# Masked attention of a two-layer decoder: one set of scores, GpSimd divides, TensorE transposes

## The edit

`stage_narrow` goes, and `stage_turned` with the mask "after" takes its place. It works on 32 pairs of heads. The scores are made once, queries on the partitions, in two buffers of two banks. VectorE takes the maxima; ScalarE takes the exponents, four instructions of 256 columns to a pair, each with its row sums; VectorE inverts the sums, and GpSimd multiplies each head's 512 columns by its two inverses, spread along the rows. TensorE transposes three of the four blocks of each head (the fourth is masked whole), VectorE moves them from PSUM to SBUF and multiplies them by the mask in the same instruction, and TensorE multiplies by the values. The result alternates between two banks, and ScalarE copies it out.

```diff
@@ new function, before stage_project_resident @@
+def blocks_of(mask):
...
+    return dict(cols=512, q=((0, 0, 2), (1, 256, 2)), turned=((0, 1, 0), (1, 1, 128), (0, 0, 256)),
+                weigh=((1, 0, 256, 0), (0, 256, 128, 0)))
+def stage_turned(nc, k, name, rows, D, scale, mask, q, kk, val, out, home=None):
+    G = P // rows
+    PG = G // 2
+    NS = B * H // G
+    NP = NS * PG
+    RP, RT = 4, 6
+    lay = blocks_of(mask)
+    W = lay["cols"]
+    at_q = {qt: (c, n * P) for qt, c, n in lay["q"]}
+    TW = len(lay["turned"]) * P
+    by_act = [u for u in range(2 * NP) if (u % 4 == 0 if mask == "causal" else u % 2 == 0 and mask is None)]
+    by_vec = [u for u in range(2 * NP) if u not in by_act]
+    (scores, maxed, negmax, exped, inverted, scaled, turned, moved_a, moved_v, weighed, stored) = (k.sems[n] for n in (
+        "scores", "scores_read", "negmax", "exp_done", "inverted", "divided", "st_ready", "act", "vec", "probs_used",
+        "out_read"))
+    def head(u):
+        i, h = divmod(u, 2)
+        s, p = divmod(i, PG)
+        b, j = divmod(s, B * H // G // B)
+        g = 2 * p + h
+        return b, j, g, rows * g
+    def mover(u):
+        if u in by_act:
+            return moved_a.s, moved_a.at(by_act.index(u) + 1)
+        return moved_v.s, moved_v.at(by_vec.index(u) + 1)
+    with ExitStack() as ctx:
+        def sb(n, shape, dtype=F32):
+            return ctx.enter_context(nc.sbuf_tensor(name + "_" + n, shape, dtype))
+        home = sb("prob", [P, RP * 2 * W]) if home is None else home
+        prob = home[:, 0:RP * 2 * W].rearrange("p (r h c) -> p r h c", r=RP, h=2)
+        pt = sb("pt", [P, RT, TW])
+        mx = sb("mx", [P, 2, 2, 2])
+        negm = sb("negm", [P, 2, 2, 2])
+        sums = sb("sums", [P, 2, 2, 2])
+        inv = sb("inv", [P, 2, 2, 2])
+        kept = sb("kept", [P, TW]) if mask == "after" else None
+        with nc.Block() as block:
+            @block.scalar
+            def _(a):
+                a.preload_act_table_set(EXP_LN)
+            if mask == "after":
+                @block.vector
+                def _(v):
+                    v.memset(kept[:, 0:P], 1.0)
+                    v.tensor_copy(kept[:, P:3 * P].rearrange("p (n c) -> p n c", n=2),
+                                  k.keep_kq[:, :].unsqueeze(1).broadcast_to([P, 2, P]))
+        with nc.Block() as block:
+            @block.tensor
+            def _(pe):
+                def plain_scores(i):
+                    if i > 1:
+                        pe.wait_ge(exped.s, exped.at(i - 1))
...
+                    for qt, c, n in lay["q"]:
+                        for h in range(2):
+                            b, j, g, r = head(2 * i + h)
+                            qs = q[r:r + D, j, b * N + qt * P:b * N + (qt + 1) * P]
+                            bank = k.ps[:, 2 * (i % 2) + h, :]
+                            ins = pe.matmul(bank[:, c:c + n * P], qs, kk[r:r + D, j, b * N:b * N + n * P],
+                                            start=(mask != "causal"), stop=True, skip_group_check=True)
+                    ins.then_inc(scores.s, 1)
+                def turn(i):
+                    pe.wait_ge(scaled.s, scaled.at(i + 1))
+                    for h in range(2):
+                        u = 2 * i + h
+                        if u > 1:
+                            pe.wait_ge(*mover(u - 2))
+                        for qt, t, c in lay["turned"]:
+                            c0 = at_q[qt][0] + t * P
+                            ins = pe.transpose(k.ps[:, 4 + h, c:c + P], prob[:, i % RP, h, c0:c0 + P], k.ident[:, :])
+                        ins.then_inc(turned.s, 1)
+                def weigh(i):
+                    s, p = divmod(i, PG)
+                    if p == 0 and s > 1:
+                        pe.wait_ge(stored.s, stored.at(s - 1))
+                    for h in range(2):
+                        pe.wait_ge(*mover(2 * i + h))
+                    for n, (t, c, w, o) in enumerate(lay["weigh"]):
+                        for h in range(2):
+                            b, j, g, r = head(2 * i + h)
+                            ins = pe.matmul(k.ps[r:r + rows, 6 + s % 2, o:o + w], val(b, t, j, g),
+                                            pt[:, (2 * i + h) % RT, c:c + w], start=(n == 0), stop=(n == 1),
+                                            skip_group_check=True)
+                    ins.then_inc(weighed.s, 1)
+                for i in range(NP + 4):
+                    if i < NP:
+                        plain_scores(i)
+                    if 0 <= i - 3 < NP:
+                        turn(i - 3)
+                    if 0 <= i - 4 < NP:
+                        weigh(i - 4)
+            @block.vector
+            def _(v):
+                def maxima(i):
+                    v.wait_ge(scores.s, scores.at(i + 1))
+                    banks = k.ps[:, 2 * (i % 2):2 * (i % 2) + 2, :]
...
+                        ins = v.tensor_reduce(mx[:, i % 2, :, :], banks.rearrange("p h (q n) -> p h q n", q=2), AX.X,
+                                              ALU.max)
+                    ins.then_inc(maxed.s, 1)
+                    v.wait_ge(maxed.s, maxed.at(i + 1))
+                    v.tensor_scalar(negm[:, i % 2, :, :], mx[:, i % 2, :, :], -scale, None, ALU.mult).then_inc(negmax.s, 1)
+                def move(u):
+                    if u >= RT:
+                        v.wait_ge(weighed.s, weighed.at((u - RT) // 2 + 1))
+                    v.wait_ge(turned.s, turned.at(u + 1))
+                    bank = k.ps[:, 4 + u % 2, 0:TW]
+                    if mask == "after":
+                        v.tensor_tensor(pt[:, u % RT, :], bank, kept[:, :], ALU.mult).then_inc(moved_v.s, 1)
+                    else:
+                        v.tensor_copy(pt[:, u % RT, :], bank).then_inc(moved_v.s, 1)
+                def invert(i):
+                    v.wait_ge(exped.s, exped.at(i + 1))
+                    if i > 1:
+                        v.wait_ge(scaled.s, scaled.at(i - 1))
+                    v.reciprocal(inv[:, i % 2, :, :], sums[:, i % 2, :, :]).then_inc(inverted.s, 1)
...
+                for i in range(NP + 5):
+                    if 0 <= i - 5 < NP and (i - 5) % PG == PG - 1 and mask != "after":
+                        store((i - 5) // PG)
+                    if i < NP:
+                        maxima(i)
+                    for u in (2 * i - 6, 2 * i - 5):
+                        if u in by_vec:
+                            move(u)
+                    if 0 <= i - 1 < NP:
+                        invert(i - 1)
+            @block.scalar
+            def _(a):
+                def exponent(i):
+                    a.wait_ge(negmax.s, negmax.at(i + 1))
+                    if i > 1:
+                        a.wait_ge(inverted.s, inverted.at(i - 1))
+                    if i >= RP:
+                        a.wait_ge(turned.s, turned.at(2 * (i - RP) + 2))
+                    for h in range(2):
+                        for qt, c, n in lay["q"]:
+                            ins = a.activation(prob[:, i % RP, h, c:c + n * P], k.ps[:, 2 * (i % 2) + h, c:c + n * P], ACT.Exp,
+                                               bias=negm[:, i % 2, h, qt:qt + 1], scale=scale,
+                                               accum_out=sums[:, i % 2, h, qt:qt + 1])
+                    ins.then_inc(exped.s, 1)
+                def move(u):
+                    if u >= RT:
+                        a.wait_ge(weighed.s, weighed.at((u - RT) // 2 + 1))
+                    a.wait_ge(turned.s, turned.at(u + 1))
+                    a.activation(pt[:, u % RT, :], k.ps[:, 4 + u % 2, 0:TW], ACT.Copy).then_inc(moved_a.s, 1)
+                def store(s):
+                    a.wait_ge(weighed.s, weighed.at((s + 1) * PG))
+                    a.activation(out[:, s * N:(s + 1) * N], k.ps[:, 6 + s % 2, 0:N], ACT.Copy).then_inc(stored.s, 1)
+                for i in range(NP + 5):
+                    if 0 <= i - 5 < NP and (i - 5) % PG == PG - 1 and mask == "after":
+                        store((i - 5) // PG)
+                    for u in (2 * i - 6, 2 * i - 5):
+                        if u in by_act:
+                            move(u)
+                    if i < NP:
+                        exponent(i)
+            @block.gpsimd
+            def _(g_):
+                for i in range(NP):
+                    g_.wait_ge(inverted.s, inverted.at(i + 1))
...
+                        for h in range(2):
+                            o = prob[:, i % RP, h, :].rearrange("p (q n) -> p q n", q=2)
+                            ins = g_.tensor_tensor(o, o, inv[:, i % 2, h, :].unsqueeze(2).broadcast_to([P, 2, N]), ALU.mult)
+                    ins.then_inc(scaled.s, 1)
...
@@ stage_narrow is taken out whole @@
-def stage_narrow(nc, k, name, scale, q, kk, vv, out):
...
@@ decoder @@
-                        stage_narrow(nc, k, "t" + unit, 32 ** -0.5, qs, ks, vv, oo)
```

(93 more changed lines are left out.)

## The computation

```python
def _mha(x, y, wq, wk, wv, ..., causal):
    ...
    q = jnp.einsum('bsc,hcd->bhsd', xn, wq)
    k = jnp.einsum('btc,hcd->bhtd', yn, wk)
    v = jnp.einsum('btc,hcd->bhtd', yn, wv)
    a = jax.nn.softmax(jnp.einsum('bhsd,bhtd->bhst', q, k) * D ** (-0.5), axis=-1)
    if causal:
        s, t = (a.shape[-2], a.shape[-1])
        mask = (jnp.arange(t)[None, :] > jnp.arange(s)[:, None]).astype(a.dtype)
        a = a * mask
    o = jnp.einsum('bhst,bhtd->bhsd', a, v)
    ...
```

## Baseline

| | |
|---|---|
| device time, median of three runs | 2130.56 us (2126.12 to 2134.76) |
| the profiled execution's own time | 2131.44 us |
| span of its trace | 2129.5 us |
| PE (TensorE matmul) busy | 1559.2 us, 73% |
| DVE (VectorE) busy | 1151.1 us, 54% |
| ACT (ScalarE) busy | 888.5 us, 42% |
| POOL (GpSimd) busy | 635.2 us, 30% |
| mean granted TensorE clock | 0.854 of full speed |

### Profiler output for the unedited kernel

One profiled execution on the slowest core, in us unless ns is written; L12 is line 12 of the kernel. 1 busy time (PEld: TensorE's weight loads), 2 busy tenths in 40 slices (PEclk: granted clock), 3 DMA queues, 4 the chain that ended last, 5 costly groups with the idle time before them and its releaser, 6 DMA issues. The chain is left out here.

```text
span 2129.5 us, 41568 instructions
## 1 busy us (share of the span) xinstructions
PE 1559.2 (73%) x15933; PEld 913.5 (43%) x15933; DVE 1151.1 (54%) x2306; ACT 888.5 (42%) x1518; POOL 635.2 (30%) x520
## 2 busy tenths in 40 slices
PE   3683584499999722969899588548888888989726
PEld 1452354133333422944456255313444444444525
DVE  2573584588887135549542457335555555555144
ACT  1351362177777421311354235223545455555304
POOL 2011113000000052727444000112455445545215
PEclk8896796599999855979999779756999999999857
DMA  8523312322120070210000000031121212211202
GB/s 219 135 74 84 90 55 67 80 42 38 36 39 15 1 264 0 79 32 0 1 1 2 0 2 2 21 109 33 43 54 32 53 32 51 52 32 25 79 11 58
DMA packets 118170, 108.87 MB, mean 51 GB/s; under 512 B 21888, under 2 KB 100904, under 8 KB 117224
## 3 DMA queue, kind: packets, MB, share of 16 engines
q1 hardware_dynamic: 115560, 101.43, 18.2%
q0 software_dynamic: 2432, 4.99, 0.9%
HBM read 58.64 MB, written 27.99 MB: 41 GB/s over the span
## 5 line engine op out<-in xcount | busy, mean ns | idle before, releaser
L1806 DVE TENSOR_REDUCE ta_mxp<-ps 128x1 f32<-128x401 f32 x512 | 264.3, 569 | 264.7 <-PE ps L1721 261.9
L2225 DVE TENSOR_REDUCE ac_mxp<-ps 128x2 f32<-128x802 f32 x256 | 239.7, 986 | 63.0 <-PE ps L2148 61.2
L2251 ACT ACTIVATE w<-ps 128x512 f32<-128x512 f32 (+1 forms) x416 | 215.1, 604 | 89.6 <-PE ps L2164 76.7
L1829 ACT ACTIVATE ta_prob<-ps 128x2048 f32<-128x2048 f32 (+1 forms) x112 | 196.5, 1755 | 120.6 <-PE ps L1761 120.6
L2148 PE MATMUL ps<-kflat,ac_qb 48*128 48x401 bf16 x512 | 111.6, 360 | 52.4 <-DMA kflat<-kd 27.5
L1757 PE MATMUL ps<-qxf,ta_k 32*128 32x256 f32 (+1 forms) x1664 | 133.6, 405 | 12.8 <-ACT ta_shiftT L1847 9.2
L1721 PE MATMUL ps<-ta_kb,ta_qb 96*128 96x401 bf16 x512 | 130.4, 355 | 13.4 <-DMA ta_kb<-ta_kh 12.7
L1893 POOL TENSOR_TENSOR yT<-ta_prob 128x1024 f32<-128x1024 f32 x40 | 94.0, 2351 | 138.5 <-ACT ta_prob L1829 117.4
L2164 PE MATMUL ps<-ac_qb,kflat 50*128 50x256 bf16 x768 | 123.7, 280 | 12.2 <-ACT w L2251 4.9
L1893 POOL TENSOR_TENSOR z<-ta_prob 128x1024 f32<-128x1024 f32 x40 | 94.1, 2353 | 107.1 <-ACT ta_prob L1829 87.4
L2184 PE MATMUL ps<-w,vflat 128*32 128x256 f32 (+1 forms) x1664 | 121.0, 408 | 0.5 <-ACT w L2251 0.5
(11 more groups left out here) (367 smaller groups left out, 3479.3 us busy)
## 6 DMA issues: line engine op xcount, KB each, us to landing
ta_kb<-ta_kh SPq DMA_DIRECT2D x128, 100.1 KB
ta_kb<-ta_kl SPq DMA_DIRECT2D x64, 100.1 KB
kflat<-kd SPq DMA_DIRECT2D x32, 150.1 KB
v<-p_vt SPq DMA_DIRECT2D x16, 256.0 KB, 3.2
a_vs<-v SPq DMA_DIRECT2D x32, 128.0 KB, 2.7
e_wi<-in_e_in SPq DMA_DIRECT2D x1, 4096.0 KB, 13.4
e_wd<-in_e_down SPq DMA_DIRECT2D x2, 2048.0 KB, 16.0
kd<-c_part SPq DMA_DIRECT2D x36, 100.0 KB, 2.3
```

Of the source, the lines that this page charges most:

```text
L1806: v.tensor_reduce(mxp[:, qt * G + g, c:c + 1], k.ps[:, turns.bank(slot), 0:401], AX.X, ALU.max).then_inc(scores_read.s, 1)
L1829: a.activation(prob[0:rows, n % 3, :, 0:w], k.ps[0:rows, 2:6, 0:w], ACT.Exp, scale=scale).then_inc(exp_done.s, 1)
L2225: v.tensor_reduce(mxp[:, :, j // 4, j % 4], k.ps[:, 2 * (m % 2):2 * (m % 2) + 2, 0:401], AX.X, ALU.max).then_inc(scores_read.s, 1)
L2251: a.activation(prob[0:rows, slot(s, u), :], k.ps[0:rows, 4 + n % 3, :], ACT.Exp, scale=scale).then_inc(exp_done.s, 1)
```

## On the chip

The kernel needs nearly the same time, 0.47% more.

The changed kernel takes 2144.5 us (median of 20 runs, 2134.77 to 2157.83) against 2134.57 us for the kernel before (20 runs): a ratio of 1.0047, 95% interval 1.0031 to 1.0064, so it is slower by 10 us, give or take 3.5. The 2130.56 us above was the median of the first three runs of the kernel before; over 20 runs the same kernel takes 4 us more. The profiled execution took 2149.38 us, its span is 2147.4 us.

The account below looks back on a forecast made before the run. TensorE, VectorE and GpSimd, nearly level, bound the touched stage: 32 pairs at 2.75 us (88 us), filling and draining 8 us, set-up 1.5 us, some 98 us against 102.5 us before. Forecast 2127 us, 8 in 10 between 2117 and 2143 us.

Parts of the forecast that it names:

- two tiny operations at about 0.17 us: Touched attention stage, VectorE: two tiny operations for each pair of heads, counted at about 0.17 us.
- VectorE's sum of 2.7 us a pair: Touched stage, VectorE per pair: maxima 1.22 us, two moves 1.12 us, two tiny operations at about 0.17 us; sum 2.7 us.
- The pace without the hold: Touched stage, steady state: three engines nearly level at 2.6 to 2.8 us, taken as 2.75 us for each of 32 pairs.
- Filling and draining: Touched stage, its start and end: filling and draining the longer chain adds about 8 us.
- the set-up: Touched stage: set-up adds 1.5 us to the pairs and the filling and draining.
- the scores: Touched stage, TensorE: making the scores takes 1.13 us a pair.
- the weighing: Touched stage, TensorE: multiplying by the values, three quarters of the scores' columns, takes about 0.85 us a pair.
- six transposes: Touched stage, TensorE: six transposes a pair at about 0.12 us each, 0.73 us.
- two moves: Touched stage, VectorE: two moves of 384 columns a pair, about 0.56 us each, 1.12 us.
- ScalarE's exponents: Touched stage, ScalarE: four exponents at 0.38 us and half a copy, 1.7 us a pair, more if row sums cost extra.
- The strongest way to the other side: Touched stage: GpSimd's products take about 1.65 us beside VectorE's moves, 3.3 us a pair, stage 115 us, time 2143 us; slower 0.24.

## Afterwards

### Why the prediction was wrong

The prediction was 2127 us, no change by half a per cent, with 2117 to 2143 us as the range. Measured were 2144.5 us against 2134.57 us, a ratio of 1.0047 (1.0031 to 1.0064): slower, clear of the noise, though by just less than the half per cent that the prediction counted as no change, and 1.5 us beyond the range. The forecast was 4 us less than the 2130.56 us known then, so the real miss is 10 us more instead of 4 us less.

**The main cause.** In the new attention VectorE negates the four maxima of a pair of heads in a tiny instruction from SBUF to SBUF. While GpSimd multiplies probabilities in SBUF, this instruction does not finish until GpSimd's running product ends: 1.00 us in the steady state, 0.17 us where GpSimd is idle. VectorE's moves and the inversion stand behind it in the queue, and GpSimd's next product waits for that inversion. So the products and VectorE's moves and inversion run one after the other, 3.15 us a pair, where they could have run side by side in 2.64 us. Four runs show it. With the negation moved to ScalarE, and nothing else altered, a pair took 2.64 us, the stage 95.8 us instead of 108.2 us, and the ratio to before was 1.0005. With a spare copy of the negation put back on VectorE beside that, a pair took 3.15 us again and the ratio was 1.0052. With GpSimd's products halved in size, the hold fell from 844 to 379 ns on average and the ratio to 1.0000, though GpSimd had more to do. With the products cut to 32 columns, which leaves out most of the division, every negation took 170 or 171 ns and a pair 2.64 us. The other way to explain the pace, that the transposes wait for GpSimd in TensorE's queue ahead of the next scores, fell: with the transposes one pair later a pair still took 3.15 us.

The Trainium skill, "SBUF — State Buffer", section "Who interferes with whom", says that VectorE and GpSimd share one pair of SBUF ports, that a `tensor_scalar` can take both of VectorE's pairs, and that the one that comes second then blocks fully until the other's instruction is done. The runs agree as to the hold and its end: held negations end 0.02 to 0.03 us behind a product's end, with whole and with halved products; no run looks at the ports themselves. The same section says that a VectorE instruction with at most one SBUF input, outside the modes that take both pairs, does not contend with GpSimd. Here too the runs agree, since the moves, which read PSUM and one SBUF tile, took 1.01 us for two behind the products in the changed kernel and 1.01 us beside a running product with the negation on ScalarE.

**The step that failed** is the term for VectorE: "two tiny operations at about 0.17 us". One of the two, the negation, cost 1.00 us in the steady state, so VectorE's sum of 2.7 us a pair became a pace of 3.15 us. Behind it lies a wrong form of the sum: each engine's time for a pair was counted alone and the largest taken as the pace, as if no engine's instruction could depend on what another is running. The trace of the kernel before had the warning. Its next attention stage negates maxima in the same way while GpSimd multiplies; these are rows by line (mean ns behind the busy time), and then a stretch of the timeline, of the kernel before:

```profile
L1814 DVE TENSOR_SCALAR ta_negm<-ta_mx 128x8 bf16<-128x8 f32 x16 | 17.3, 1080 | 0.8 <-DVE ta_mx L1809 0.3
...
L1455 DVE TENSOR_SCALAR ta_negm<-ta_mx 128x8 bf16<-128x8 f32 x16 | 2.9, 184 | 0.6
```

```profile
1490.52 2.37 POOL L1893 TENSOR_TENSOR yT<-ta_prob 128x1024 f32<-128x1024 f32 x1 [0.45 <-ACT ta_prob L1829]
1491.56 0.19 DVE L1809 TENSOR_REDUCE ta_mx<-ta_mxp 128x8 f32<-128x32 f32 x1
1491.78 1.16 DVE L1814 TENSOR_SCALAR ta_negm<-ta_mx 128x8 bf16<-128x8 f32 x1
```

The same operation on the same shape takes 184 ns in the touched stage, where GpSimd was idle, and 1080 ns in the next, where it ends at 1492.94 us, 0.05 us behind GpSimd's product. Two rows of equal shape with unequal means hinted that the negation's price depends on GpSimd. The maximum just ahead of it also goes from SBUF to SBUF, and it ran inside the same product in its usual 0.19 us: not every such instruction is held.

**What held, and what was luck.** The pace without the hold was forecast as 2.75 us and is 2.64 us, set by TensorE. Filling and draining were forecast as 8 us and come to 11.3 us there (95.8 us less 32 pairs at 2.64 us). The two errors cancel: 96 us was forecast for both together, without the set-up, and 95.8 us measured. Of the terms, the scores (1.13 us) and the weighing (0.85 us forecast, 0.84 us measured) were right; six transposes took 0.88 to 0.92 us (0.73 forecast) and two moves 1.01 us (1.12). ScalarE's exponents, priced by a row without row sums, started 0.45 us apart instead of 0.38 us, which did not bind.

**The strongest way to the other side** was that GpSimd's products would take 1.65 us each beside VectorE's moves, a price that no row of the trace before gives. They took 1.04 us, less than the 1.29 us that the prediction counted, with the moves beside them too. A pair became slow by the opposite effect: GpSimd is not slowed by VectorE here, VectorE is held by GpSimd.

**What stays open.** The stage explains 6 to 7 us of the 10 us. Some 3 us more lie behind it: from its end to the end of the trace the program takes 799.1 and 799.2 us in two traces of the kernel before, 802.5 us with the change and 799.9 to 803.3 us in the altered kernels. A part of that is in the next attention stage, whose score products start over 525.1 and 525.3 us in two traces of the kernel before, 529.7 us with the change, where one stretch of 100 us had a mean granted clock of 0.93, and 526.3 to 527.3 us in the altered kernels. Compared by ratio to before, the changed kernel and four altered ones lie some 2 to 7 us above what their stages alone would give. Why was not tried; the part ahead of the stage alone scatters by 7 us between executions of one kernel.

### What to carry to other kernels

Before work is given to GpSimd, look up what VectorE does from SBUF to SBUF in the same stretch, however small: an instruction that is held lasts to the end of GpSimd's running one, and all that is queued behind it waits too. In these traces the negation was held, and elsewhere in the kernel before a subtraction of two SBUF tiles was (0.23 us alone, up to 0.83 us, ending 0.08 us behind GpSimd's instruction); a maximum over SBUF columns and the inversion were not. If a held instruction feeds the chain, make it on ScalarE, or cut GpSimd's instructions shorter; here that took 12 and 10 us off the stage. And compare ends of instructions on the two engines: ends that coincide whatever the starts are the mark of a hold that no semaphore shows.

### What the runs showed of the hardware

- GpSimd's float32 product of 512 columns took 1.04 us where the second operand was two inverses spread along the row, and 1.29 us where both operands were full tiles. Four products of 256 columns took 2.33 us, two of 512 took 2.04 us.
- ScalarE's exponent of 256 columns with row sums took 472 ns and a read of the sum of 204 ns behind it, which overlaps the next exponent: four starts lay 0.45 us apart. Without row sums a logarithm of 256 columns took 383 ns and a plain copy 379 ns, both in the kernel before.
- VectorE's maxima from PSUM (1.19 to 1.23 us) and its moves kept their length beside GpSimd's products. Of the instructions from SBUF to SBUF in the stage the negation was held, and the inversion was not: where it began inside a product, it took its usual 0.16 to 0.18 us, and in three traces it ended 0.7 us or more ahead of the end of a product of 512 columns.
